# Null attention's first values made at the end of the routed experts, early products in three norms, and paired rounds

## What was changed

- The values of batch 0 of null attention are made at the end of the routed layer: the value half of Wkv (four pieces of 512 KB) is loaded during its tiles, PE makes the four products after the last tile and before the returned rows are turned, and ACT copies them into a buffer that holds the layer's hidden tiles until then.
- Products of batch 0 are issued by PE inside the normalisation, into banks that it has done with: two of null attention's four query products, and queries, keys and values of the context and of the masked attention. The engines that copy them out still do so after the normalisation. The context of batch 0 is loaded in the normalisation as well.
- In null attention the products with the values are made for two rounds together, in every second round, with a third buffer for the turned tiles; each front product has a seat of its own in a table, and the value products may come later than the first scores of their batch.

```diff
+                if early is not None:
+                    early(pe, gi, scaled, rooted, centred)
                 spread_inverse(gi)
+            if early is not None:
+                early(pe, NG, scaled, rooted, centred)
 
         @block.scalar
...
+class EarlyFront:
+
+
+
+    def __init__(self, g, tag, banks, loads):
+        self.banks = banks
+        self.ready = g.sem(f"{tag}_shared_ready")
+        self.ld = [g.sem(f"{tag}_loaded{j}") for j in range(2)] if loads else None
+
...
+    PT = 3 if pairs else 2
+    pT = sb("pT", [P, PT, GA * NB, 2, P])
     if not divide:
...
     def values_due(n):
-        return 2 <= n <= NR + 1 and (n - 2) % VR == VR - 1
+        every = 2 if pairs else VR
+        return 2 <= n <= NR + 1 and (n - 2) % every == every - 1
...
+            return [("front", b + 1, name[1])] if b + 1 < B and not made(b + 1, name[1]) else []
...
+    first = [("front", 0, k) for k in early] + first
+    first += [("front", 0, k) for k in range(len(front)) if not made(0, k) and k not in early]
...
+        if n < len(early):
+            return g.bank[early[use[2]]]
...
+            def values_of(n):
+                if pairs:
+                    values((n - 2) // VR - 1)
+                values((n - 2) // VR)
...
+        pre = EarlyFront(g, "ca", {0: 4, 1: 5, 2: 0}, True)
+
+        def early(pe, at, scaled, rooted, centred):
+            if at == 2:
+                pe.wait_ge(wl, 16 * 3)
+                pe.wait_ge(scaled, 1)
+                pe.wait_ge(rooted, 1)
+                front[0][1](pe, g.bank[4], 0).then_inc(pre.ready, 1)
+            elif at == 3:
+                pe.wait_ge(rooted, 2)
+                front[1][1](pe, g.bank[5], 0).then_inc(pre.ready, 1)
+            elif at == 4:
+                pe.wait_ge(centred, 3)
+                front[2][1](pe, g.bank[0], 0).then_inc(pre.ready, 1)
+
+        layer_norm_phase(g, "n1x", prefetch=prefetch, prepare=prepare, early=early)
 
...
-        r = sb("r", [P, 2, WIDTH])
+        r = na_v[:, 0].rearrange("p (j w) -> p j w", j=2)
         lgT = r[:, 0]
-        h = sb("h", [P, 2, WIDTH])
+        h = na_v[:, 1].rearrange("p (j w) -> p j w", j=2)
...
+                    if i in (10, 14, 18, 22):
+
+                        k = (i - 10) // 4
+                        sp.wait_ge(na_made, 8)
+                        sp.dma_start(na_Wk[:, k], feature_rows(A["L2_xattn_Wkv"])[:, k, KC * D:2 * KC * D])\
+                          .then_inc(na_v_loaded, 16)
...
+                pe.wait_ge(na_v_loaded, 16 * KC)
+                for n in range(4):
+                    t, half = divmod(n, 2)
+                    if n >= 2:
+                        pe.wait_ge(na_v_taken, n - 1)
+                    for k in range(KC):
+                        mm = pe.matmul(g.bank[6 + n % 2][:], na_cx[:, 0, k, t * P:(t + 1) * P],
+                                       na_Wk[:, k, half * 512:(half + 1) * 512], start=(k == 0), stop=(k == KC - 1))
+                    mm.then_inc(na_v_made, 1)
...
+                act.wait_ge(sq, NT)
+                act.wait_ge(yp, NT)
+                for n in range(4):
+                    t, half = divmod(n, 2)
+                    act.wait_ge(na_v_made, n + 1)
+                    act.activation(na_v[:, t, half * 512:(half + 1) * 512], g.bank[6 + n % 2][:], ACT.Copy)\
+                       .then_inc(na_v_taken, 1)
...
-                sp.dma_start(Wq[:], feature_rows(A["L2_xattn_Wq"])).then_inc(wl, 16)
+                sp.dma_start(Wq[:], feature_rows(A["L2_xattn_Wq"])).then_inc(wq_loaded, 16)
...
+            pre = EarlyFront(g, "na", {0: 4, 2: 5}, True)
+
+            def early(pe, at, scaled, rooted, centred):
+                if at == 2:
+                    pe.wait_ge(wq_loaded, 16)
+                    pe.wait_ge(scaled, 1)
+                    pe.wait_ge(rooted, 1)
+                    front[0][1](pe, g.bank[4], 0).then_inc(pre.ready, 1)
+                elif at == 3:
+                    pe.wait_ge(rooted, 2)
+                    front[2][1](pe, g.bank[5], 0).then_inc(pre.ready, 1)
+
+            layer_norm_phase(g, "n2x", prefetch=prefetch, prepare=prepare, early=early)
+
             def load_after(sp, b, ready, ready_at, valued, R):
-                sp.wait_ge(ready, ready_at[("front", b, len(front) - 1)])
+                if b == 0:
+                    sp.wait_ge(pre.ld[0], 16)
+                else:
+                    sp.wait_ge(ready, ready_at[("front", b, len(front) - 1)])
 
...
-                             project(Wo, IC), finish, wl, 6, load=load, n_loads=1, load_after=load_after,
-                             null={"values": nv, "out": Wo}, divide=True, made=lambda b, k: b < 2 and k in (1, 3, 5, 7))
+                             project(Wo, IC), finish, wl, 5, load=load, n_loads=1, load_after=load_after,
+                             null={"values": nv, "out": Wo}, divide=True, pairs=True, made=lambda b, k: (b < 2 and k in (1, 3, 5, 7)) or (b == 0 and k >= 8), pre=pre,
+                             late=(8, 9, 10, 11),
+                             place=[[[("front", 0)], [("front", 1)], []],
+                                    [[("front", 2)], [("null",)], [("front", 3)]],
+                                    [[("front", 4)], [("project",)], []],
+                                    [[("front", 6)], [], []],
+                                    [[("front", 8)], [("front", 5)], []],
+                                    [[("front", 9)], [], []],
+                                    [[("front", 10)], [("front", 7)], []],
+                                    [[("front", 11)], [], []]])
         layer_norm_phase(g, "nax", src=g.XN, dst=g.X, gain=gain, shift=shift, resid=g.X, eps=g.eps6)
...
+        pre = EarlyFront(g, "ma", {0: 4, 1: 5, 2: 0}, True)
+
+        def early(pe, at, scaled, rooted, centred):
+            if at == 3:
+                pe.wait_ge(projections, 32)
+                pe.wait_ge(scaled, 1)
+                pe.wait_ge(rooted, 1)
+                q_product(pe, g.bank[4], 0).then_inc(pre.ready, 1)
+            elif at == 4:
+                pe.wait_ge(pre.ld[0], 16)
+                pe.wait_ge(rooted, 2)
+                k_product(pe, g.bank[5], 0).then_inc(pre.ready, 1)
+                pe.wait_ge(centred, 3)
+                v_product(pe, g.bank[0], 0).then_inc(pre.ready, 1)
+
+        layer_norm_phase(g, "n3x", prefetch=prefetch, prepare=prepare, early=early)
```

More of the change, by code:

```diff
@@ L135, in build @@
             na_k = g.sb("na_k", [P, 2, 8, N + 1], F32, keys)
+            na_v = g.sb("na_v0", [P, 2, 16 * 64], F32, keys)
             if STAGES >= 4:
-                routed_ffn_layer(g, na_k)
+                routed_ffn_layer(g, na_k, na_v)
                 end_layer(True)
             if STAGES >= 5:
-                null_attention_layer(g, na_k)
+                null_attention_layer(g, na_k, na_v)
                 end_layer(False)
@@ L177, in layer_norm_phase @@
 def layer_norm_phase(g, tag, src=None, dst=None, gain=None, shift=None, resid=None, rms_gain=None, eps=None,
-                     prefetch=None, prepare=None, by_position=False, loaded=None, aside=None, store=None):
+                     prefetch=None, prepare=None, by_position=False, loaded=None, aside=None, store=None, early=None):
     nc = g.nc
@@ L561, in attention_stream @@
                      stack=None,
-                     divide=False, made=lambda b, k: False, place=None, late=()):
+                     divide=False, pairs=False, made=lambda b, k: False, place=None, late=(), pre=None):
     nc = g.nc
@@ L586, in attention_stream @@
     prob = sb("prob", [P, 2, 4, W])
-    pT = sb("pT", [P, 2, GA * NB, 2, P])
+    PT = 3 if pairs else 2
+    pT = sb("pT", [P, PT, GA * NB, 2, P])
     if not divide:
@@ L593, in attention_stream @@
     outT = sb("outT", [P, OC, N])
-    (scored, maxed, exped, turned, copied_v, copied_a, ready, freed_v, freed_a, valued, inverted, widened, scaled) = (
+    (scored, maxed, exped, turned, copied_v, copied_a, freed_v, freed_a, valued, inverted, widened, scaled) = (
         g.sem(f"{tag}_{n}") for n in ("scored", "maxed", "exped", "turned", "copied_by_vector", "copied_by_scalar",
-                                      "shared_ready", "freed_by_vector", "freed_by_scalar", "valued", "inverted",
+                                      "freed_by_vector", "freed_by_scalar", "valued", "inverted",
                                       "widened", "scaled"))
-    ld = [g.sem(f"{tag}_loaded{j}") for j in range(2)] if n_loads else None
+    ready = g.sem(f"{tag}_shared_ready") if pre is None else pre.ready
+    if n_loads:
+        ld = [g.sem(f"{tag}_loaded{j}") for j in range(2)] if pre is None or pre.ld is None else pre.ld
+    early = {} if pre is None else pre.banks
     S = [g.bank[u] for u in range(4)]
@@ L633, in values_due @@
     def values_due(n):
-        return 2 <= n <= NR + 1 and (n - 2) % VR == VR - 1
+        every = 2 if pairs else VR
+        return 2 <= n <= NR + 1 and (n - 2) % every == every - 1
```

(59 more changed lines are left out.)

## The program it belongs to

```python
# layer before: routed experts (two of eight experts for each token), added to x
# null attention, for each batch b of 8, on n = layernorm(x):
q = n @ Wq                        # 256 x 1024: 16 heads of 64
k, v = split(ctx @ Wkv)           # ctx 256 x 512, Wkv 512 x 2048
k = concat(null_key, k); v = concat(null_value, v)      # 257 keys
a = softmax(q @ k.T / sqrt(64))   # 256 x 257 for each head
x = x + layernorm(concat_heads(a @ v) @ Wout)
# context attention and masked attention have the same shape:
# q from n = layernorm(x); keys and values from the context (and from n in the first)
```

## Where the time went without the edit

| | before |
|---|---|
| time, median of 3 runs | 2409.68 us (2406.53 to 2409.85) |
| time of the profiled execution | 2406.33 us |
| span of the profiled execution | 2404.3 us |
| PE busy | 2080.2 us (87%) |
| PEld busy | 1553.0 us (65%) |
| DVE busy | 1269.8 us (53%) |
| ACT busy | 1011.2 us (42%) |
| POOL busy | 276.2 us (11%) |

### Its profile

How to read it: one execution, slowest core, us unless ns; L and a number is a source line. 1 busy time by engine, 2 the same in 40 slices (tenths; PEclk the granted TensorE clock), 3 DMA queues, 4 the chain that set the end, 5 groups by cost and what they waited for, 6 DMA issues and landing times. The chain is left out here.

```text
span 2404.3 us, 38368 instructions
## 1 busy us (share of the span) xinstructions
PE 2080.2 (87%) x14693; PEld 1553.0 (65%) x14693; DVE 1269.8 (53%) x2530; ACT 1011.2 (42%) x2844; POOL 276.2 (11%) x374
## 2 busy tenths in 40 slices
PE   6869998899997679779999999978998999795696
PEld 4546766566665569756666666656886777663585
DVE  5447776688886235446445445555543555554013
ACT  3236665577776235314333233343221444333122
POOL 0100000122221434300000000012002000001212
PEclk8989999999999989889999999998999999998798
DMA  3000000112121722330000000001001000004352
GB/s 129 18 1 1 1 1 19 44 45 50 43 52 46 256 74 72 96 141 18 10 1 9 10 10 1 1 1 32 1 1 68 27 27 1 21 1 154 119 193 79
DMA packets 91986, 112.68 MB, mean 47 GB/s; under 512 B 20152, under 2 KB 75456, under 8 KB 90912
## 3 DMA queue, kind: packets, MB, share of 16 engines
q1 hardware_dynamic: 86864, 96.65, 13.2%
q0 software_dynamic: 4944, 13.59, 1.6%
HBM read 77.79 MB, written 25.08 MB: 43 GB/s over the span
## 5 line engine op out<-in xcount | busy, mean ns | idle before, releaser
L920 ACT ACTIVATE ca_prob<-bank,ca_nmax 128x512 f32<-128x512 f32 x256 | 174.0, 690 | 74.9 <-DVE ca_nmax L987 74.9
L920 ACT ACTIVATE na_prob<-bank,na_nmax 128x257 f32<-128x257 f32 x256 | 118.0, 474 | 205.3 <-DVE na_nmax L987 205.3
L987 DVE TENSOR_REDUCE ca_nmax<-bank 128x1 f32<-128x512 f32 x256 | 164.0, 682 | 42.0 <-PE bank L774 42.0
L788 PE MATMUL bank<-cst,ca_prob 128*128 128x128 f32 x1024 | 141.5, 280 | 7.6 <-DVE ca_pT L993 5.9
L788 PEld LDWEIGHTS bank<-cst,ca_prob 128*128 128x128 f32 x1024 | 111.8, 142 | 54.0 <-issue 45.3
L920 ACT ACTIVATE ra_prob<-bank,ra_nmax 128x256 f32<-128x256 f32 x256 | 118.1, 481 | 65.0 <-DVE ra_nmax L987 65.0
L987 DVE TENSOR_REDUCE na_nmax<-bank 128x1 f32<-128x257 f32 x256 | 90.8, 417 | 82.6 <-PE bank L774 82.6
L2142 PE MATMUL bank<-sf_h,sf_W 128*128 128x512 f32 x512 | 120.5, 396 | 0.3 <-DVE sf_h L2214 0.3
L2036 PE MATMUL bank<-na_Wkv,na_cxT 128*128 128x512 f32 x256 | 115.4, 595 | 0.0
L2142 PEld LDWEIGHTS bank<-sf_h,sf_W 128*128 128x128 f32 x512 | 95.9, 188 | 24.3 <-DVE sf_h L2214 1.1
L987 DVE TENSOR_REDUCE ra_nmax<-bank 128x2 f32<-128x512 f32 x128 | 82.0, 683 | 39.1 <-PE bank L774 39.1
(11 more groups left out here) (469 smaller groups left out, 4622.8 us busy)
## 6 DMA issues: line engine op xcount, KB each, us to landing
xl_w<-in_L_ffn_w SPq DMA_DIRECT2D x16, 1024.0 KB, 7.6
rf_sent<-rf_w SPq DMA_DIRECT2D x13, 390.0 KB, 5.5
rf_xin<-rf_sent SPq DMA_DIRECT2D x39, 128.0 KB, 2.0
dp_cx<-in_ctx_tok SPq DMA_DIRECT2D x4, 1024.0 KB, 14.4
ca_v<-in_ctx_values SPq DMA_DIRECT2D x8, 512.0 KB, 4.7
rf_W<-in_L_ffn_w SPq DMA_DIRECT2D x8, 512.0 KB, 10.0
rf_rows<-rf_back SPq DMA_DIRECT2D x8, 512.0 KB, 4.7
na_Wkv<-in_L_xattn_Wkv SPq DMA_DIRECT2D x1, 4096.0 KB, 16.1
```

The costliest lines, as they stand in the source:

```text
L788: mm = pe.transpose(TB[f % 2][:, j * P:(j + 1) * P], prob[:, n % 2, u, c0:c0 + P], ident)
L920: e = act.activation(prob[:, n % 2, u, hh * keys:(hh + 1) * keys], S[u][:, hh * keys:(hh + 1) * keys], ACT.Exp, bias=nmax[:, n % 2, u, hh: ...
L987: v.tensor_reduce(nmax[:, n % 2, u], S[u][:, 0:W].rearrange("p (h k) -> p h k", h=per), AX.X, ALU.max, negate=True).then_inc(maxed, 1)
```

## Measured

Run time went down by 1.6%.

The changed kernel takes 2369.23 us (median of 4 runs, 2365.14 to 2374.99) against 2409.1 us before: the ratio is 0.9838, with a 95% interval of 0.9821 to 0.9856, or 39.9 us less. The profiled execution after has a span of 2365.8 us, 38.5 us less than before.

The account below looks back on a forecast made before the run. The prediction took PE to set the time in null attention, busy 147.94 of 150 us in the rounds. Gains of 12.4 + 4 + 4 + 2 = 22.4 us gave 2387 us, with 2379 to 2398 us for 8 in 10.

Parts of the forecast that it names:

- four predicted terms: Gains of 12.4 us at null attention's start, 4 us in its rounds, 4 us in context and 2 us in masked attention.
- The rounds: Null attention's rounds: pairing removes no arithmetic; of PE's visible idle time, some 7 us over 520 us, 4 us go.
- the start of null attention: Before null attention's first scores: 17.4 us less work, about 4 us later turning, 1 us charged; net gain 12.4 us.
- context attention: Context attention's start: of 7.9 us to first scores, about 4 us stay as copies and longer normalisation; gain 4 us.
- masked attention: Masked attention's start, 13.4 us: key and value products still hold the norm's block open, DVE's copies follow; gain 2 us.
- The danger named in the prediction: Null attention's 64 rounds: uneven seats make PE wait 0.45 us each, 29 us, giving 2416 us; chance of slower 0.03.
- The values of batch 0: 13.9 us out: Value products leave null attention's start (13.9 us) for the routed layer's end, where turning starts about 4 us later.
- Two query products in null attention's norm: Two query products go into gaps of null attention's normalisation: 3.5 us saved, 1 us charged for exceeding the gaps.
- The step that the key and value products hold the norm's block open: Masked attention: key and value products, some 3.5 us each, run after the norm's last group and hold its block open.

## Review

### Why the gain was nearly twice the predicted one

The main cause of the gain: the kernel spends less PE time on the way to and inside null attention. Its start is 17.1 us shorter and its 64 rounds are 12.3 us shorter, 29.4 of 38.5 us of span. Each of the four predicted terms was a gain, as forecast; the sum (22.4 us) was too small. The rounds gained 8.3 us more than predicted, the start of null attention 4.7 us, context attention 4.3 us and masked attention 1.5 us, and 2.7 us were lost elsewhere.

- **The rounds: 4 us predicted, 12.3 us measured.** This is the step that failed. The prediction took PE's visible idle time, 2.06 us in 150 and so 7 us in all, as the limit of what can be gained there, and took a part of it. With the new seats alone (values of each round still multiplied singly) the rounds took 494.9 us against 501.8 us: 6.9 us less, as PE's idle time in them went from 7.8 to 1.5 us and not only by 4. And the pairing brought a further 5.4 us (489.5 us) out of time that counts as busy: PE's busy time went from 493.4 to 486.8 us. Two runs of 8 value matmuls hold PE for 2 x 1.02 us, one run of 16 for 1.88 us, though neither shows idle time. The limit was wrong, because it counted only idle time.
- **The danger named in the prediction, that uneven seats cost 0.45 us in each round or 29 us, is real but had been met by the table.** With the pairing and the old seats the rounds took 517.7 us, 28.2 us more than with the new seats and 15.9 us more than before. The prediction had PE wait for ACT and DVE; of 28.1 us of waits, 25.6 us were for DVE's copies out of the shared bank and 2.5 us for the exponentials: in rounds without value work two products for one bank stood next to each other, and PE waited up to 1.28 us for each copy. The new table puts the turning of the tiles, or the values, between them, and the query copies ahead of DVE's division.
- **The values of batch 0: 13.9 us out, 4 us lost at the routed layer's end, predicted net 9.9 us.** With the values put back behind the normalisation the first exponential came 12.6 us later. The loss was over-sized by 1.7 us: the turning of the returned rows does start 3.8 us later, 13.7 us after the last tile instead of 9.9 us, but two groups of rows are then ready and go through in one run, and the normalisation begins only 2.3 us later with respect to the last tile.
- **Two query products in null attention's norm: 3.5 us saved, 1 us charged for a longer norm.** From the first matmul of the norm to the first one behind it took 22.4 us before and 22.1 us after: nothing was lost. Beside their own time the early products bring a clock, a term that the prediction left out. The null product behind the norm took 5.30 us before, at a granted clock that fell from 1.00 to 0.50 as it began (0.68 on average). With two query products inside the norm it took 3.61 us at 1.00, in all five kernels that have them. With no product in any of the three norms it took 6.44 us at 0.55. By the Trainium skill, "TensorE: Matmul & The Clock Gate", Part 1, the clock gate goes by how busy PE has been recently, and it has two levels, 1.2 and 2.4 GHz. The trace agrees: in the kernel after, the clock was 0.55 over the first 5.3 us of the norm and 1.00 from there to the end of the null product.
- **Context attention: 4 us predicted, 8.3 us measured.** The prediction left 4 of 7.9 us for copies and a longer norm. With the early products of all three layers taken out again, the first exponential here comes 6.3 us later. The remaining 2.0 us is the clock in code that the change leaves alone: in the profiled execution before, the last product of register attention and the spreading of the means took 3.62 and 3.45 us, and 1.97 and 2.05 us in all six traces of kernels with the change or most of it (3.1 us); against this the first products behind the norm took 5.28 us before and 6.30 us with the early ones taken out (1.0 us). As there is one trace of the kernel before, it stays open whether this is chance or comes with the change. The early products are worth more than their seat in a gap: behind the norm PE takes 6.30 us for 16 matmuls of 256 columns, inside it 1.99 us for 8.
- **Masked attention: 2 us predicted, 3.5 us measured** (3.2 us when taken out again). The step that the key and value products hold the norm's block open was right; they run at full clock (3.62 us each), where behind the norm 8 matmuls of the query product alone took 3.75 us. Not all of the clock is won: PE then stands 3.6 us for DVE's copies, and the first scores and the product behind them take 1.96 and 4.36 us, where before they took 1.05 and 3.72 us.
- **Elsewhere 2.7 us were lost**, mostly between context attention and the first routed tile (99.2 us against 96.2 us). By the trace 2.6 us of these 3.0 us are there by the time the rows are turned for sending: the router's 16 matmuls took 3.64 us at a granted clock of 0.50, before 1.92 us at 1.00, and the 8 behind them 1.97 us, before 1.09 us. The five other kernels that share this code took 3.49 to 3.64 us for the router's matmuls and 97.4 to 98.4 us for the stretch. Why the kernel before had the full clock there, in its one trace, stays open.

### What to carry to other kernels

On an engine that sets the time, idle time in the profile is no upper bound of what reordering can gain: compare start-to-start times of the same work in short and long runs, here 1.02 us for 8 matmuls and 1.88 us for 16. When work is joined into fewer places, look at what it used to separate: two products for one bank need other work between them that is as long as the copy out, and the copy must not stand behind other work of its engine, or the joining loses more than it brings. And small pieces put into a sparse stretch of PE can be worth more than their own time, where they keep the clock up for what follows, as for the null product (3.61 us against 5.30 and 6.44 us). Where PE still has to wait for copies behind them, the low clock can come back at the next matmuls, as in masked attention. Taking all of them out of three normalisations cost 16 us in the trace.

### What the runs showed of the hardware

- A change from one kind of matmul work to another and back costs PE time that appears as busy: 0.16 us for each join of two runs of value matmuls (1.88 us against 2 x 1.02 us from start to start). Over 32 joins PE's busy time fell by 6.6 us and the rounds by 5.4 us.
- The normalisation of null attention starts at a granted clock of 0.50 to 0.55 and has 0.99 to 1.00 in its later part. Behind it and 1.8 us of idle time, the next product ran at 0.68 and 0.55 (null product 5.30 and 6.44 us). With two query products inside the normalisation the same gap of 1.76 us did not bring the clock down (3.61 us at 1.00, in five kernels).
- The same code can run at either clock. The query product behind the first scores of context attention took 1.99 us in two of the five kernels with early products, at a granted clock of 1.00, and 2.74, 3.78 and 3.78 us in the other three (0.72, 0.50 and 0.50), though these five do not differ up to there. PE had stood 2.57 us for the copies just before those scores in all five. Differences of some 3 us between two single traces need a second look at unchanged code.
